# Attention of a fused transformer layer: stages reordered, fill matmuls added, and the loop over batches written out

## The edit

Each engine's list of a round is put in a new order. On PE the transposes of the next batch (`x_turn(b + 1)`) move from the head of a round to the end of the round before, `project_qk` comes first, `x2_turn`, `values` and `logits` follow `sums`, and `ranks` moves to the next round (batch b-4), as do `place` on DVE and `scatter` on POOL. On POOL `rope` comes first, and the selects come after the scatter and the low halves. The logits and the ranks get parts of two different PSUM banks. `keep_busy` puts 12, 12 and 20 bfloat16 matmuls of 128 by 128 by 128, whose product nobody reads, ahead of the third and fourth scores and the sums. All 20 rounds of every engine are written out, so that every wait has a constant.

```diff
@@ -186,13 +186,15 @@
         AS = [ps("AS0", [P, 512]), ps("AS1", [P, 512])]
         AT = [ps("AT0", [P, 512]), ps("AT1", [P, 512])]
 
+        LG, RK = (bank[:, 0:2 * E].rearrange("p (a e) -> p a e", a=2) for bank in (A7, A6))
+
         acc = [A7[:, 0:D], AQ[:, 0, 0:D], AQ[:, 1, 0:D], AS[0][:, 0:D], AS[1][:, 0:D]]
 
         names = ("tokw_in tokb_in emb_mm emb_ok pe_out const_in qwo_in h_in hr_in w1st w2st cleared ready wcv w1hi w2hi w1lo w2lo "
                  "ve1_ok rsp1 rs1_ok xn_ok xT_ps xh_ok xl_ok qk_ps v_ps v_ok rt_ok rope_ok hi_ok lo_ok "
                  "rows_in qk_in s_ps s_max mt_ps mt_ok mrow st_ps exp_ok sel_ok sum_ps pv_ps rc_ok on_ok "
                  "oh_ok ol_ok pj_ps h2_ok h2_out gate_step ve2_ok rsp2 rs2_ok x2_ok x2b_ok x2t_ps x2t_ok "
...
@@ -209,12 +211,7 @@
 
         def rounds(eng, one):
 
-            for b in range(3):
-                one(b, b % 2)
-            with eng.Fori(0, (NB - 4) // 2) as g:
-                one(g * 2 + 3, 1)
-                one(g * 2 + 4, 0)
-            for b in range(NB - 1, NB + 3):
+            for b in range(NB + 4):
                 one(b, b % 2)
 
         CONSTS = [(ident, "ident"), (ident_b, "ident_b"), (mask_m, "mask_m"), (mask_t, "mask_t"),
...
-            load_w1(0)
 
             def one(b, par):
-                if there(b) and there(b - 1):
-                    await_(sp, "w1lo", b)
-                    load_w1(b)
                 if there(b + 1):
                     await_(sp, "xn_ok", b + 1)
                     load_rows(H, b + 1, s["h_in"])
-                if there(b - 1):
-                    await_(sp, "w2lo", b - 1)
-                    load_w2(b - 1)
+                if there(b):
+                    await_(sp, "w1lo", b)
+                    load_w1(b)
+                    await_(sp, "w2lo", b)
+                    load_w2(b)
+                if there(b - 4):
+                    store_h2(b - 4)
                 if there(b - 3):
-                    store_h2(b - 3)
+
+                    normed, stored = b - 3, 32 * (b - 3)
+                    if not isinstance(b, int):
+                        normed, stored = sp.to_reg(normed), sp.to_reg(stored)
+                    await_(sp, "x2_ok", normed)
+                    await_(sp, "h2_out", stored)
+                    load_rows(HR, b - 3, s["hr_in"])
                 if there(b):
                     spread(b, par)
                 if there(b - 1):
                     move_maxima(b - 1, 1 - par)
-                if there(b - 2):
-
-                    normed, stored = b - 2, 32 * (b - 2)
-                    if not isinstance(b, int):
-                        normed, stored = sp.to_reg(normed), sp.to_reg(stored)
-                    await_(sp, "x2_ok", normed)
-                    await_(sp, "h2_out", stored)
-                    load_rows(HR, b - 2, s["hr_in"])
 
             rounds(sp, one)
...
             def one(b, par):
-                if there(b - 2):
-                    select(b - 2, range(2))
                 if there(b):
                     rope(b)
-                if there(b - 2):
-                    select(b - 2, range(2, 4))
-                if there(b - 3):
-                    rsqrt(mv2, rs2, nm2, nb2, "2", b - 3)
+                if there(b + 1) and there(b):
+                    rsqrt(mv1, rs1, nm1, nb1, "1", b + 1)
+                if there(b - 4):
+                    scatter(b - 4)
                 if there(b):
                     lows(b)
                 if there(b - 2):
+                    select(b - 2, range(4))
                     select(b - 2, range(4, 6))
-                if there(b + 1) and there(b):
-                    rsqrt(mv1, rs1, nm1, nb1, "1", b + 1)
+                if there(b - 3):
+                    rsqrt(mv2, rs2, nm2, nb2, "2", b - 3)
                 if there(b - 2):
                     select_tail(b - 2)
                 if there(b - 3):
                     gates(b - 3)
-                    scatter(b - 3)
 
             rounds(pool, one)
             pool.wait_ge(s["scattered"], 64 * NB)
...
             def one(b, par):
-                if there(b):
-                    x_high(b, par)
                 if there(b - 3):
                     o_high(b - 3)
                 if there(b - 2):
                     exps(b - 2, 0)
+                if there(b):
+                    highs(b)
                 if there(b - 1):
                     v_copy(b - 1, 1 - par)
+                if there(b + 1) and there(b):
+                    xn_apply(b + 1)
                 if there(b - 2):
                     exps(b - 2, 1)
+                    exps(b - 2, 2)
+                    exps(b - 2, 3)
                 if there(b):
-                    highs(b)
-                if there(b - 2):
-                    exps(b - 2, 2)
+                    w_high(b, 0)
+                if there(b + 1) and there(b):
+                    x_high(b + 1, 1 - par)
                 if there(b - 3):
                     x2_apply(b - 3)
-                if there(b - 2):
-                    exps(b - 2, 3)
+                if there(b):
+                    w_high(b, 1)
                 if there(b - 3):
                     x2_turned(b - 3)
                     x2_copy(b - 3)
-                if there(b - 1):
-                    w_high(b - 1, 1)
-                if there(b + 1) and there(b):
-                    xn_apply(b + 1)
-                if there(b - 3):
                     gate_exp(b - 3)
-                if there(b):
-                    w_high(b, 0)
 
             xn_apply(0)
+            x_high(0, 0)
 
             rounds(act, one)
...
@@ -652,47 +644,48 @@
 
             def place(b, link):
                 dve.wait_ge(s["rk_ps"], b + 1)
-                ranked = A7[:, 32:32 + 2 * E].rearrange("p (a c e) -> p a c e", a=2, c=1).to_broadcast([P, 2, 2, E])
+                ranked = RK[:, :, :].rearrange("p a (c e) -> p a c e", c=1).to_broadcast([P, 2, 2, E])
                 nc.vector.tensor_tensor(prod[:, :, :, :], onehot[:, :, :, :], ranked, ALU.mult)
                 link(nc.vector.tensor_tensor(run[:, :], run[:, :], cnt[:, 0, :], ALU.add))
                 nc.vector.tensor_reduce(slotf[:, :, :], prod[:, :, :, :], AX.X, ALU.add)
                 link(nc.vector.tensor_tensor(run[:, :], run[:, :], cnt[:, 1, :], ALU.add))
+                await_(dve, "scattered", 64 * b)
                 nc.vector.tensor_copy(slotu[:, :, :], slotf[:, :, :]).then_inc(s["slot_ok"], 1)
 
             norm1_stats(0)
+            x_low(0, 0)
 
...
             def one(b, par):
-                link = Chain(dve, s["route_step"], (b - 3) * RS, s["cleared"])
-                if there(b):
-                    x_low(b, par)
+                link = Chain(dve, s["place_step"], (b - 4) * 2, s["cleared"])
+                link2 = Chain(dve, s["route_step"], (b - 3) * RS, s["cleared"])
                 if there(b - 3):
                     o_low(b - 3)
+                if there(b):
+                    rotate(b)
+                if there(b - 4):
+                    place(b - 4, link)
+                if there(b + 1) and there(b):
+                    norm1_stats(b + 1)
                 if there(b - 1):
                     maxima(b - 1, 0)
-                if there(b):
-                    rotate(b)
-                if there(b - 1):
                     maxima(b - 1, 1)
-                if there(b - 3):
-                    residual(b - 3, link)
-                if there(b - 1):
                     maxima(b - 1, 2)
                     maxima(b - 1, 3)
+                if there(b - 3):
+                    residual(b - 3, link2)
+                if there(b):
+                    w_low(b, 0)
+                if there(b - 1):
                     maxima_turned(b - 1, 1 - par)
                 if there(b + 1) and there(b):
-                    norm1_stats(b + 1)
-                if there(b - 3):
-                    choose(b - 3, link)
-                if there(b - 1):
-                    w_low(b - 1, 1)
+                    x_low(b + 1, 1 - par)
+                if there(b):
+                    w_low(b, 1)
                 if there(b - 2):
                     o_sums(b - 2)
                     o_norm(b - 2)
                 if there(b - 3):
-                    place(b - 3, link)
-                    assert link.n == RS, link.n
-                if there(b):
-                    w_low(b, 0)
+                    choose(b - 3, link2)
 
             rounds(dve, one)
...
@@ -718,6 +711,12 @@
                 mm(out, xh_, wl_, start=False, stop=False)
                 return mm(out, xl_, wh_, start=False, stop=stop)
 
+            def keep_busy(n, b):
+
+                await_(pe, "rt_ok", 2 * (b if there(b) else NB - 1) + 2)
+                for _ in range(n):
+                    mm(AQ[:, 1, 512 - P:512], ident_b[:, :], ident_b[:, :], start=True, stop=True, skip_group_check=True)
+
...
@@ -744,6 +743,7 @@
 
             def project_v(b, par, newer):
                 pe.wait_ge(s["xl_ok"], newer)
```

(52 more changed lines are left out.)

## What the kernel has to compute

```python
h = concat([cls_and_patches(x, W, b), txt], axis=1)        # 16 x 165 x 256
h = h + attn(layernorm(h), W_qkv, W_o)                     # rope on q and k, causal softmax
# moe: top-2 of x @ router_w, softmax of the two as gates;
# per expert: normed(x + w2(gelu(w1 x + b1)) + b2) * gamma + beta, summed by gate
h = h + moe(layernorm(h), router_w, w1, b1, w2, b2, gamma, beta)
```

## The kernel as it stood

| | |
|---|---|
| time, median of 3 runs | 811.07 us (810.54 to 813.04) |
| the profiled execution's own time, its span | 807.35 us, 805.4 us |
| share of the span: PE, PEld, DVE, ACT, POOL | 75%, 60%, 58%, 42%, 55% |
| attention ends and the experts' tile loop is under way, about | 505 us |
| one round: first matmul of project_qk (PE) | 235.19 us |
| the end of its rotate (DVE) | 238.79 us |
| choose (DVE) of the same round, start to end | 249.96 to 251.90 us |
| the granted PE clock from 85 to 425 us, in stretches of 20 us | 0.66 to 0.84 |

### One profiled run, no edit

One profiled execution on the slowest core, in us unless ns is written; L12 is line 12 of the kernel. 1 busy time (PEld: TensorE's weight loads), 2 busy tenths in 40 slices (PEclk: granted clock), 3 DMA queues, 4 the chain that ended last, 5 costly groups with the idle time before them and its releaser, 6 DMA issues. The chain is left out here.

```text
span 805.4 us, 22294 instructions
## 1 busy us (share of the span) xinstructions
PE 602.0 (75%) x7096; PEld 483.1 (60%) x7097; DVE 469.5 (58%) x1207; ACT 341.8 (42%) x734; POOL 439.4 (55%) x576
## 2 busy tenths in 40 slices
PE   6335787777787877786774300999999999999991
PEld 4223565555665555564553200889989889988771
DVE  1136777667776676775662312368666667665752
ACT  1014445444344444434433100656555556555550
POOL 4024466666666676736655330056666666666663
PEclk9667877878877787876876655899999999999996
DMA  6233332333332243331321019112323322223211
GB/s 204 73 86 88 97 99 71 110 112 109 109 110 83 80 113 109 109 106 44 105 70 36 26 48 314 28 37 47 53 39 52 52 48 42 37 41 48 41 22 20
DMA packets 77133, 62.84 MB, mean 78 GB/s; under 512 B 38949, under 2 KB 72182, under 8 KB 76694
## 3 DMA queue, kind: packets, MB, share of 16 engines
q1 hardware_dynamic: 59862, 44.00, 19.6%
q0 software_dynamic: 14224, 11.95, 9.3%
q10 hardware_dynamic: 2992, 6.17, 2.3%
HBM read 36.28 MB, written 17.54 MB: 67 GB/s over the span
## 5 line engine op out<-in xcount | busy, mean ns | idle before, releaser
L1078 PE MATMUL HP<-xh,W1H 128*128 128x256 f16 (+1 forms) x464 | 119.9, 260 | 1.6 <-issue 0.8
L1079 PE MATMUL HP<-xl,W1H 128*128 128x256 f16 (+1 forms) x464 | 118.8, 258 | 0.0
L1080 PE MATMUL HP<-xh,W1L 128*128 128x256 f16 (+1 forms) x464 | 118.8, 258 | 0.0
L392 POOL DMA_INDIRECT slots<-XR,slotu x64 | 79.3, 1239 | 67.3 <-DVE slotu L660 46.7
L1093 PE MATMUL OP<-W2H,hh 128*128 x392 | 106.8, 273 | 0.2
L1095 PE MATMUL OP<-W2H,hl 128*128 x392 | 106.8, 273 | 0.0
L1094 PE MATMUL OP<-W2L,hh 128*128 x392 | 106.8, 273 | 0.0
L1137 ACT ACTIVATE hf<-HP,b1s 128x256 f32<-128x256 f32 (+1 forms) x232 | 88.3, 431 | 22.9 <-PE HP L1080 22.9
L1318 POOL TENSOR_TENSOR xb<-X,b2s 128x512 f32<-128x512 f32 (+1 forms) x29 | 30.1, 1040 | 122.4 <-DVE r L1248 97.8
L1240 DVE TENSOR_TENSOR hl<-hf,hh 128x512 f16<-128x512 f32 (+1 forms) x116 | 74.2, 648 | 28.4 <-ACT hh L1147 28.2
L1330 POOL DMA_INDIRECT out<-y,du x49 | 81.3, 1659 | 13.9 <-issue 11.6
(11 more groups left out here) (196 smaller groups left out, 1564.3 us busy)
## 6 DMA issues: line engine op xcount, KB each, us to landing
stg<-in_w SPq DMA_DIRECT2D x32, 512.0 KB, 4.9
X<-slots SPq DMA_DIRECT2D x20, 258.0 KB, 2.7
QA<-qkh SPq DMA_DIRECT2D x64, 41.2 KB
KA<-qkh SPq DMA_DIRECT2D x64, 41.2 KB
out<-HR SPq DMA_DIRECT2D x16, 128.0 KB
W2L<-in_patch_t SPq DMA_DIRECT2D x6, 288.0 KB, 8.4
H<-in_txt SPq DMA_DIRECT2D x16, 91.0 KB
HR<-in_txt SPq DMA_DIRECT2D x16, 91.0 KB
```

Source lines behind the costliest of these rows:

```text
L392: nc.gpsimd.indirect_dma_start(out=a["slots"], out_offset=bass.IndirectOffsetOnAxis(ap=slotu[0:n, half, c:c + 1], axis=0), in_=XR[0:n, hal ...
L1078: mm(out, wh, xh[:, par, k, 0:n], start=(k == 0), stop=False)
L1079: mm(out, wh, xl[:, par, k, 0:n], start=False, stop=False)
L1080: ins = mm(out, wl, xh[:, par, k, 0:n], start=False, stop=(k == KD - 1))
```

## Forecast, written ahead of the run

The prediction took a loop of waits through several engines in the attention stage as the bound. Its terms summed to 24.3 us a round against 24.2, with 13 us saved at both ends: 798 us, range 770 to 824 us.

## On the chip

The kernel now needs 4.8% more time.

| | before | after |
|---|---|---|
| time, median | 811.71 us | 850.45 us |
| ratio to before, 95% interval | | 1.048 (1.0453 to 1.0507) |
| span of the profiled execution | 805.4 us | 850.9 us |
| rotate of the fifth batch to rotate of the last, 11 rounds | 118.1 to 384.1 us, 24.2 each | 119.8 to 425.6 us, 27.8 each |
| from there to the end of the span | 421.3 us | 425.3 us |

The change makes the kernel 4.8% slower. The two profiled executions lie 45.5 us apart, a little more than the medians (38.7 us); of this 39.8 us lie in eleven rounds, 1.7 ahead of them and 4.0 behind them. After the change nine of the eleven rounds took 27.2 to 27.6 us, the first 29.8 and the last 30.3; before, ten took 23.6 to 24.1 us and the last 27.7.

What follows compares the result with a forecast made beforehand.

Steps and rivals of the forecast that it cites:

- the sum of the round: Attention loop through GpSimd, PE and DVE: 22.8 us, plus 1 and 0.5 us, makes 24.3 us, so the steady round hardly moves.
- GpSimd's string: GpSimd's list ahead of the sums: scatters to last select 12.96 us, rsqrt with tail select 2.3, plus 0.5 waiting for statistics.
- PE's leg: PE after the tail select: 2.4 us to the end of values, logits about 1 at full clock, x2_turn 0.6.
- the way in which the forecast might fail: Slower end, chance 0.32: PE idles before the sums, clock stays at 0.50, 2.5 us more a round, 833 us.
- The last leg: From project_qk's first matmul to the end of rotate: 3.6 us, plus 1 us as choose and o_low hold rotate.
- The ends: Rounds without scatters at both ends of the attention stage: shorter by up to 5.9 us each, 13 us in all.
- Written-out waits: Waits with constants in the written-out rounds: counted as nothing.
- The fill matmuls: On PE in the attention rounds: the new order fills PE's idle time; no size of their own given.

## Afterwards

### Why the prediction was wrong

The forecast was 798 us; the kernel after took 850.45. It added up the new loop of a round through GpSimd, PE and DVE by the durations that the pieces had before and got 24.3 us, the length of the old round (24.2). So the steady rounds were to stay as they were, and the rounds without scatters at both ends were to gain 13 us.

**Main cause of the slower kernel.** The new order puts GpSimd's four scatters, 6.4 us with the gap ahead of them, into the loop that sets the length of a round: rope, first rsqrt, scatters, low halves, selects, second rsqrt, tail select, then PE's sums, values and logits, then choose, o_low and rotate on DVE, which release the next rope. Before, they ran while PE projected and DVE rotated. With the scatters moved behind the tail select, and second buffers so that nothing waits for their landing, the kernel took 814.4 us instead of 850.45; with the second buffers alone it took 845.76. By the ratios of these two runs to the kernel before, the scatters' place is worth 32 us of the 39 us lost. That the loop runs this way, scatters included, was in the prediction. The mistake was its length.

**The step that failed: the sum of the round, predicted 24.3 us, was 27.2 us in the round read after** (from the rope at 260.61 to that at 287.83 us), and 27.8 us on average over eleven rounds. These 3.5 us a round make some 38 us of the miss of 52. By its terms:

| term | predicted | measured |
|---|---|---|
| rope to the end of the tail select (GpSimd) | 15.7 | 17.9 |
| from there to the end of the logits (PE) | 4.0 | 5.5 |
| from there through choose, o_low and rotate to the next rope | 4.6 | 3.8 |

- GpSimd's string was mis-sized by 2.2 us. The first rsqrt waited 1.2 us for its statistics, not 0.5, because place and the statistics stand behind rotate on DVE. The scatters took 6.4 us with the gap ahead of them, not 5.9. The six selects took 3.64 us, not 2.8, because DVE makes the low half of W1 beside them: with that operation cut to 64 of 1024 columns they took 2.66 us.
- PE's leg was mis-sized by 1.5 us. It was reckoned at full clock; the half clock was named only as the way in which the forecast might fail, at 2.5 us a round and 833 us in all. Ahead of the leg and within the sums PE waited 3.66, 0.93 and 1.04 us for selects, and then x2_turn (the transposes of the second norm's rows) and most of values ran at a granted clock of 0.50: 1.11 us instead of 0.6, and 2.38 us instead of the 1.31 of the round before. With 70 fill matmuls instead of 20 ahead of the sums the clock still fell and the time stayed (851.6 us), so no run shows what the full clock would give back.
- The last leg was over-counted by 0.8 us: project_qk runs beside choose and o_low, and only DVE's operations count there.
- A saving in one term isn't a saving in the sum. With W1's low half cut to 64 columns the kernel took 849.92 us in spite of the faster selects: six of eleven rounds were shorter, at 26.6 to 26.9 us, but three took 28.4 us, and in the one of them that was read the half clock lasted into project_qk and rotate waited 1.04 us for it.

**The ends were counted as a gain of 13 us and cost 5.7 us.** Rounds without scatters were taken to be shorter by the scatters' time. At the front the second rotate came 4.6 us earlier than before (54.27 against 58.82 us), but the fifth 1.7 us later. The fourth round has no scatters and still took 27.3 us (rotates at 92.56 and 119.83 us): DVE waited 5.20 us in it for the next rows of H. SyncE issues these behind the moves of q, k and the maxima, and DVE now wants their statistics ahead of the maxima. DVE's timeline of that round:

```profile
99.35 0.75 DVE L550 BATCH_NORM_STATS2 st<-H 128x6 f32<-128x256 f32 x2 [5.20 <-DMA H<-in_txt]
```

At the back there was nothing to gain: a batch is scattered four rounds behind its projections (three before), so all of the last five rounds have scatters. Behind the last rotate the kernel after took 4.0 us longer than before; what made it longer is open.

**Written-out waits were counted as nothing.** With nothing but its loop written out the kernel before took 803.7 us, 1.2% less. That gain is in the 850.45 us too, if it is as large in the new order (not tried), so the new order alone would cost some 47 us rather than 39. Even with the scatters behind the tail select (814.4 us) it then stays 11 us behind the old order written out; what holds those 11 us is open.

**The fill matmuls** were expected to lie in idle time, and they do: without them the kernel took 849.82 us. That part of the forecast was right.

### What to carry to other kernels

When a list is reordered, write down the whole loop of a round through all engines, and ask of each long operation what ran beside it before; a wait taken from one engine's list can cost more than it gives if it puts another engine's operations, here 6.4 us, between two others that had hidden them. Price each term at what will stand beside it in the new order (the granted clock of that stretch, the operation that another engine runs beside it), not at its old duration. A long issue of DMAs belongs where its engine waits anyway; here a second buffer was the price of that place, and it took the kernel from 845.76 to 814.4 us.

### What the runs showed of the hardware

DVE and GpSimd held each other up. DVE's operation that makes the low half of W1, with two inputs in SBUF, took 1.22 us in the kernel after with no GpSimd operation beside it, and 4.50 us beside GpSimd's low halves of q and k and its selects:

```profile
85.51 1.22 DVE L597 SCALAR_TENSOR_TENSOR W1L<-stg,W1H 128x1024 f16<-128x1024 f32 x1 [1.31 <-ACT W1H L478]
...
271.05 4.50 DVE L597 SCALAR_TENSOR_TENSOR W1L<-stg,W1H 128x1024 f16<-128x1024 f32 x1
```

The selects took 3.64 us beside it, and 2.66 us when it was cut to 64 of 1024 columns. Cut so, it took 0.19 us at its shortest and 3.50 us beside them. Whole or cut it lost 3.3 us there, so its length was mostly waiting. The Trainium skill, "SBUF — State Buffer", section "SBUF: two separate sides", says that a DVE operation with two SBUF inputs and a GpSimd operation that reads SBUF contend for a port pair which one of them holds for its whole instruction while the other blocks. The trace agrees with the blocking; it also shows DVE held for 3.3 us while GpSimd ran several instructions (1.44 us of low halves, then selects), so it did not get its turn at the first boundary between two of them. It went the other way round when the scatters stood behind the tail select: the low half of W1 started 0.24 us ahead of GpSimd's second rsqrt and took 1.19 us, while the first operation of that rsqrt took 1.03 us, against 0.23 in the kernel after.

With 70 instead of 20 fill matmuls ahead of the sums PE ran them for 4.07 us, at a granted clock of 1.00. Behind them came a wait of 0.87 us, half of the sums and a wait of 0.93 us, and in the second half of the sums the clock was at 0.51. Keeping PE busy ahead of a stretch did not keep the clock through it here.
